# Cross-attention with routed experts: query and output projections as three f16 products in place of f32 operands

## What was changed

Both projections take f16 operands in two parts (first part, and the rest that the rounding left), and sum three products (first by first, first by second, second by first) in PSUM. The weights are scaled by 64 and the weighed values by 16; the scale goes out in the exponential, in the maximum's scale and in the residual sum. ScalarE's copy out of `TR` now makes the first part, and a new VectorE instruction makes the second part from `TR` and the first part; this new instruction, and no longer the copy, frees `TR` and lets the projection start. The full weights are loaded to another place, and split once ahead of the ticks.

```diff
-        wq_sb = projecting[:, 6 * D:8 * D].rearrange("p (c n) -> p c n", c=DC)
-        wo_sb = sb("wo_sb", [P, DC, D])
+        wq_sb = projecting[:, 6 * D:8 * D].bitcast(F16).rearrange("p (a c n) -> p a c n", a=2, c=DC)
+        wo_sb = sb("wo_sb", [P, 2, DC, D], F16)
-        xnT = projecting[:, 4 * D:6 * D].rearrange("p (t c k) -> p t c k", t=2, c=DC)
+        xnT = projecting[:, 4 * D:6 * D].bitcast(F16).rearrange("p (a t c k) -> p a t c k", a=2, t=2, c=DC)
-        atT = sb("atT", [P, DC, P])
+        atT = sb("atT", [P, 2, DC, P], F16)
...
# TensorE: project_q
-                    last = mm(PJ[:, f * 2 * P:(f + 1) * 2 * P], wq_sb[:, c, f * P:(f + 1) * P],
-                              xnT[:, :, c, :], start=c == 0, stop=c == DC - 1, skip_group_check=True)
+                    for n, (xa, wa) in enumerate(PRODUCTS):
+                        last = mm(PJ[:, f * 2 * P:(f + 1) * 2 * P], wq_sb[:, wa, c, f * P:(f + 1) * P],
+                                  xnT[:, xa, :, c, :], start=c == 0 and n == 0, stop=c == DC - 1 and n == 2, skip_group_check=True)
# TensorE: project_out
-                    last = mm(PJ[:, 0:D], atT[:, c, :], wo_sb[:, c, :], start=c == 0, stop=c == DC - 1)
+                    for n, (xa, wa) in enumerate(PRODUCTS):
+                        last = mm(PJ[:, 0:D], atT[:, xa, c, :], wo_sb[:, wa, c, :], start=c == 0 and n == 0, stop=c == DC - 1 and n == 2)
# TensorE, ahead of the ticks
-            pe.wait_ge(wq_in, 32)
+            pe.wait_ge(w_lo, 1)
...
+            pe.wait_ge(w_lo, 2)
# ScalarE: take_xnT, take_atT, expo
-                A(xnT, TR[:].rearrange("p (t c k) -> p t c k", t=2, c=DC), ACT.Copy).then_inc(tr_empty, 1)
+                A(xnT[:, 0], TR[:].rearrange("p (t c k) -> p t c k", t=2, c=DC), ACT.Copy).then_inc(xn_hi, 1)
-                A(atT[:], TR[:, 0:D].rearrange("p (c k) -> p c k", c=DC), ACT.Copy).then_inc(tr_empty, 1)
+                A(atT[:, 0], TR[:, 0:D].rearrange("p (c k) -> p c k", c=DC), ACT.Copy, scale=A_SCALE).then_inc(at_hi, 1)
...
# ScalarE, ahead of the ticks
             act.wait_ge(k_hi, DC)
+            act.wait_ge(wq_in, 32)
+            A(wq_sb[:, 0], wq_in_full, ACT.Copy, scale=Q_SCALE).then_inc(w_hi, 1)
             place_keys(act, kh, 1, range(4))
-            act.wait_ge(wq_in, 32)
+            act.wait_ge(w_lo, 1)
             take_q(0)
...
+            act.wait_ge(wts_in, 64)
+            A(wo_sb[:, 0], wo_in_full, ACT.Copy, scale=Q_SCALE).then_inc(w_hi, 1)
# VectorE: new functions
+            def normed_rest(p):
+                dve.wait_ge(xn_hi, p + 1)
+                V.tensor_tensor(xnT[:, 1], TR[:].rearrange("p (t c k) -> p t c k", t=2, c=DC), xnT[:, 0], ALU.subtract).then_inc(tr_empty, 1)
+
+            def weighed_rest(m):
+                if not tile_there(m):
+                    return
+                dve.wait_ge(at_hi, m + 1)
+                V.scalar_tensor_tensor(atT[:, 1], TR[:, 0:D].rearrange("p (c k) -> p c k", c=DC), A_SCALE, atT[:, 0],
+                                       ALU.mult, ALU.subtract).then_inc(tr_empty, 1)
# VectorE: tick
                 take_max(n, 0)
                 take_max(n, 1)
+                if more and p > 0:
+                    normed_rest(p + 1)
                 normalise(m)
...
                 take_max(n, 4)
                 if par == 0 and (p, "count") in PJ_USE:
                     route((p - 6) // BATCH_PAIRS, 4, count=PJ_USE[p, "count"])
+                take_max(n, 5)
+                weighed_rest(m)
                 if b is not None:
                     route(b, 1)
-                take_max(n, 5)
+                take_max(n, 6)
                 if b is not None:
                     route(b, 2)
-                take_max(n, 6)
                 take_max(n, 7)
# VectorE, ahead of the ticks
+            normed_rest(0)
             dve.wait_ge(wq_in, 32)
+            V.tensor_scalar(bq_sb[:], bq_sb[:], Q_SCALE, None, ALU.mult)
+            dve.wait_ge(w_hi, 1)
+            V.scalar_tensor_tensor(wq_sb[:, 1], wq_in_full, Q_SCALE, wq_sb[:, 0], ALU.mult, ALU.subtract).then_inc(w_lo, 1)
...
+            normed_rest(1)
             dve.wait_ge(wts_in, 64)
+            dve.wait_ge(w_hi, 2)
+            V.scalar_tensor_tensor(wo_sb[:, 1], wo_in_full, Q_SCALE, wo_sb[:, 0], ALU.mult, ALU.subtract).then_inc(w_lo, 1)
# VectorE, after the ticks
                 second_parts(t, t, t, 0)
+                if t == 0:
+                    weighed_rest(TILES - 1)
```

More of the change, by code:

```diff
@@ L27 @@
 KREST = SK - P
-M_SCALE = 16.0
+Q_SCALE, A_SCALE = 64.0, 16.0
+M_SCALE = 16.0 * Q_SCALE
+PRODUCTS = ((0, 0), (0, 1), (1, 0))
 KEY_FIRST, KEY_SECOND, KEY_REST = 0, 122, 244
@@ L148, in bass_xattn_moe @@
         bv_bc = rest[:, 1024:1024 + D]
+        wq_in_full, wo_in_full = (rest[:, at:at + DC * D].rearrange("p (c n) -> p c n", c=DC) for at in (1280, 1792))
         cst = sb("cst", [P, C_ALL])
@@ L250, in bass_xattn_moe @@
         piece_lo = [sem("piece_second_part_gpsimd"), sem("piece_second_part_vector")]
+        w_hi, w_lo = sem("projections_first_part"), sem("projections_second_part")
+        xn_hi, at_hi = sem("normed_first_part"), sem("weighed_first_part")
         init_done = sem("constants_made")
@@ L360, in _ @@
             sp.dma_start(cst[:], cst_in).then_inc(cst_in_s, 16)
-            sp.dma_start(wq_sb, wqT.rearrange("(c p) n -> p c n", p=P)).then_inc(wq_in, 16)
+            sp.dma_start(wq_in_full, wqT.rearrange("(c p) n -> p c n", p=P)).then_inc(wq_in, 16)
             sp.dma_start(bq_sb[:], bq).then_inc(wq_in, 16)
@@ L365, in _ @@
             sp.dma_start(bv_bc, bv.unsqueeze(0).broadcast_to([P, D])).then_inc(wv_in, 16)
-            sp.dma_start(wo_sb[:], woT.rearrange("(c p) n -> p c n", p=P)).then_inc(wts_in, 16)
+            sp.dma_start(wo_in_full, woT.rearrange("(c p) n -> p c n", p=P)).then_inc(wts_in, 16)
             sp.dma_start(wr_sb[:], wr.rearrange("(c p) n -> p c n", p=P)).then_inc(wts_in, 16)
@@ L849, in _ @@
                 tick(n)
-            PRODUCTS = ((0, 0), (0, 1), (1, 0))
             def turn_tokens(t, j, g):
@@ L968, in expo @@
                     act.wait_ge(pv_done, TURNS * (k - 2) + g + 1)
-                A(SX[:, k % 2, g * 4 * P:(g + 1) * 4 * P], ST[turn % 2], ACT.Exp, scale=HD ** -0.5).then_inc(exp_done, 1)
+                A(SX[:, k % 2, g * 4 * P:(g + 1) * 4 * P], ST[turn % 2], ACT.Exp, scale=HD ** -0.5 / Q_SCALE).then_inc(exp_done, 1)
             def take_weighed(m):
@@ L1165, in add_residual @@
                 dve.wait_ge(x2_stored, 16 * m + 16)
-                V.tensor_tensor(x2[:, m % 2, :], PJ[:, 0:D], xr[:, m % 2, :], ALU.add).then_inc(pj_empty, 1)
+                V.scalar_tensor_tensor(x2[:, m % 2, :], PJ[:, 0:D], 1 / (A_SCALE * Q_SCALE), xr[:, m % 2, :], ALU.mult, ALU.add).then_inc(pj_empty, 1)
                 dve.wait_ge(pj_empty, use + 1)
@@ L1388, in _ @@
                 keys_rest(f)
+            normed_rest(0)
             dve.wait_ge(wq_in, 32)
+            V.tensor_scalar(bq_sb[:], bq_sb[:], Q_SCALE, None, ALU.mult)
+            dve.wait_ge(w_hi, 1)
+            V.scalar_tensor_tensor(wq_sb[:, 1], wq_in_full, Q_SCALE, wq_sb[:, 0], ALU.mult, ALU.subtract).then_inc(w_lo, 1)
+            dve.wait_ge(w_lo, 1)
             take_q_rest(0)
```

## The program it belongs to

```python
n = layernorm(x)                                    # (4, 1024, 256)
q, k, v = n @ Wq.T + bq, ctx @ Wk.T + bk, ctx @ Wv.T + bv
attn = softmax(q @ k.T / sqrt(16)) per head         # 16 heads, 154 keys
x = x + (attn @ v) @ Wo.T + bo
n2 = layernorm(x)
top_w, top_idx = top_k(softmax(n2 @ router_w + router_b), 2)
x = x + sum over the two experts of top_w * gelu(n2 @ up.T) @ down.T
```

## Baseline

| | before |
|---|---|
| median of 3 runs | 824.98 us (822.09 to 830.55) |
| profiled execution | 822.32 us, span 820.5 us |
| granted TensorE clock, mean | 0.965 |
| busy: TensorE, VectorE, ScalarE, GpSimd | 730.4, 451.0, 473.7, 483.6 us |
| 100 to 200 us: TensorE, VectorE, ScalarE, GpSimd | 87.66, 73.30, 71.00, 58.68 us |
| 200 to 300 us: TensorE, VectorE, ScalarE, GpSimd | 85.62, 70.15, 64.05, 64.44 us |
| 420 to 820 us: TensorE, VectorE, ScalarE, GpSimd | 379.81, 172.08, 217.50, 239.05 us |

### One profiled run, no edit

One profiled execution on the slowest core, in us unless ns is written; L12 is line 12 of the kernel. 1 busy time (PEld: TensorE's weight loads), 2 busy tenths in 40 slices (PEclk: granted clock), 3 DMA queues, 4 the chain that ended last, 5 costly groups with the idle time before them and its releaser, 6 DMA issues.

```text
span 820.5 us, 20818 instructions
## 1 busy us (share of the span) xinstructions
PE 730.4 (89%) x6130; PEld 523.5 (64%) x6131; DVE 451.0 (55%) x1286; ACT 473.7 (58%) x832; POOL 483.6 (59%) x663
## 2 busy tenths in 40 slices
PE   6698999789888989788499999989999999999994
PEld 4466777567666767566266666655766766776663
DVE  3666777967687757874245653434434444444441
ACT  2167777577576757565357556454664656656441
POOL 7135555467675767486445587666656665566543
PEclk9889999999999999999599999999999999999998
DMA  6524444324442343431488989889988998898982
GB/s 166 97 86 120 132 123 124 113 86 123 124 119 83 105 121 123 94 86 27 122 137 143 151 128 140 119 125 133 146 146 141 134 143 133 140 141 126 171 128 47
DMA packets 225652, 99.41 MB, mean 121 GB/s; under 512 B 175745, under 2 KB 215042, under 8 KB 225570
## 3 DMA queue, kind: packets, MB, share of 16 engines
q1 hardware_dynamic: 208082, 79.82, 46.0%
q0 software_dynamic: 15760, 18.05, 15.3%
q10 hardware_dynamic: 1728, 0.47, 0.5%
HBM read 36.70 MB, written 18.03 MB: 67 GB/s over the span
## 4 chain that ended last, share of the span: by engine, by line
PE 42%; DMA 20%; issue 9%; DVE 9%; POOL 8%; SPq 5%; ACT 5%; POOLq 1%; ACTq 0%; DVEq 0%
PE banks L870 11%; PE banks L884 10%; DMA out_dram<-projecting,ids 9%; PE banks L721 6%; DMA out_dram<-hi,ids 4%; DMA out_dram<-lo,ids 3%; PE banks L672 3%; DVE mx L1134 2%; PE banks L685 2%; SPq L397 2%; POOL list_dram L530 2%; POOL gate L498 2%; PE banks L709 2%; SPq L400 2%; PE banks L731 2%
## 5 line engine op out<-in xcount | busy, mean ns | idle before, releaser
L870 PE MATMUL banks<-W,projecting 128*128 x852 | 199.8, 385 | 4.9 <-issue 4.8
L884 PE MATMUL banks<-W,SX 128*128 x1704 | 197.9, 273 | 2.0 <-DVE projecting L1434 1.3
L884 PEld LDWEIGHTS banks<-W,SX 128*128 128x128 f16 x1704 | 166.3, 98 | 37.2 <-issue 3.7
L1427 DVE SCALAR_TENSOR_TENSOR area<-SX,area 128x512 f16<-128x512 f32 x142 | 98.5, 694 | 157.0 <-ACT area L1074 155.4
L1134 DVE TENSOR_REDUCE mx<-banks 128x2 f32<-128x308 f32 x256 | 115.2, 472 | 67.7 <-PE banks L685 65.4
L498 POOL TENSOR_TENSOR gate<-gate 128x1 f32<-128x1 f32 x182 | 80.4, 442 | 114.2 <-DMA out_dram<-projecting,ids 31.6
L870 PEld LDWEIGHTS banks<-W,projecting 128*128 128x128 f16 x852 | 84.2, 99 | 94.7 <-issue 13.5
L1070 ACT ACTIVATE SX<-banks 128x512 f32<-128x512 f32 x142 | 84.6, 596 | 62.6 <-PE banks L870 59.8
L721 PE MATMUL banks<-SX,W 128*34 128x128 f32 x1536 | 109.9, 281 | 9.8 <-DVE attn L1156 5.1
L969 ACT ACTIVATE SX<-banks 128x512 f32<-128x512 f32 x160 | 91.8, 596 | 43.9 <-PE banks L709 43.6
L721 PEld LDWEIGHTS banks<-SX,W 128*34 128x34 f32 x1536 | 79.7, 114 | 35.1 <-issue 16.7
(11 more groups left out here) (157 smaller groups left out, 1023.6 us busy)
## 6 DMA issues: line engine op xcount, KB each, us to landing
hi<-experts_dram SPq DMA_DIRECT2D x32, 256.0 KB, 3.2
lo<-experts_dram SPq DMA_DIRECT2D x32, 256.0 KB, 3.3
area<-area SPq DMA_DIRECT2D x192, 32.0 KB
projecting<-x_dram SPq DMA_DIRECT2D x16, 256.0 KB, 2.9
xr<-x_dram SPq DMA_DIRECT2D x32, 128.0 KB
out_dram<-x SPq DMA_DIRECT2D x32, 128.0 KB
n_dram<-n SPq DMA_DIRECT2D x32, 128.0 KB
SX<-area SPq DMA_TRANSPOSE x142
```

The lines of the kernel that those rows point to most:

```text
L870: last = mm(UP[par][u], xgT[:, par, xa, c, :], W16[:, bass.ds(v + (at + wa * PIECE), PIECE)], start=c == 0 and n == 0, stop=c == DC - 1 an ...
L884: last = mm(Y[:, 0:D], hT[slot][:, k // 4, ha, k % 4], W16[:, bass.ds(v + (at + wa * PIECE), D)], start=k == 0 and n == 0, stop=k == F // ...
L1427: V.scalar_tensor_tensor(hN[slot][:, u, 1], hh[:, par, u * 512:(u + 1) * 512], H_SCALE, hN[slot][:, u, 0], ALU.mult, ALU.subtract).then_in ...
```

## Expected

The prediction took TensorE, in program order, to pace the attention stage: 1.2 us a pair over about 13 pairs, 16 us, some 3 us hidden, 1 us for weights, stated as about +13. Expected: 837 us, 826 to 847 (8 in 10).

## On the chip

Change in run time: +2.0%.

| | before | after |
|---|---|---|
| median | 823.54 us (817.66 to 830.55, 4 runs) | 837.75 us (833.96 to 841.28, 4 runs) |
| ratio | | 1.0196, 95% interval 1.0111 to 1.0281 |
| profiled execution, span | 822.32, 820.5 us | 839.79, 838.0 us |
| busy: TensorE, VectorE | 730.4, 451.0 us | 722.3, 470.3 us |
| granted clock, mean | 0.965 | 0.957 |

The change made the kernel slower by 2%. TensorE is busy for 8.1 us less and VectorE for 19.3 us more. The ratio is that of fast runs, without the one of 830.55 us before, and so not quite the quotient of the two medians.

The account below looks back on a forecast made before the run.

Parts of the forecast that it names:

- a cost of 16 us spread over all pairs of ticks: Attention stage: each pair of ticks grows by 1.2 us, over about 13 of the 16 pairs, 16 us.
- Shorter products: Both projections: six f16 products take 0.70 us against 0.86; 64 groups save 11 to 13 us of TensorE, mostly on path.
- The wait for VectorE in every tick: Output projection: second part behind a maximum costs 0.44 us; start 0.75 us later, less 0.2 saved, tick grows 0.5 us.
- The wait for the normed tokens: Query projection, even ticks: second part costs some 0.69 us; start 0.6 us late, 0.4 given back; even ticks grow 0.7 us.
- 1.2 us a pair: Growth of an odd and an even tick together: 0.5 us and 0.7 us.
- The start: Ahead of the ticks: preparing the weights adds 1 us.
- What hides: Last ticks, following GpSimd's list scatters, hide their growth; pairs that end waiting for the packed queries hide some 3 us.

## Afterwards

### Why the total came out as forecast, and the reasons did not

The forecast was 837 us and the kernel took 837.75, but that was luck: a cost of 16 us spread over all pairs of ticks did not occur, and one of 10.6 us in three ticks, with 3.3 us at the start where 1 was forecast, stood in its place. (The forecast's own terms, 16 less 3 plus 1, add up to 14 us, not to the 13 it states.) Below, a tick is called quiet when it has no routing work and no long wait.

- **Shorter products: the size right, part of it off the path.** Six f16 products of 256 columns were put at 0.70 us against 0.86 for two f32 ones. On the chain of waits those of the query projection take 0.67 to 0.69 us at full clock (0.83 us from the first start to the last end). With the query projection changed alone, quiet even ticks fell to 11.15 us, from 11.5 to 11.6 before. The forecast had most of the saving on the path; the output projection of an odd tick is not on it, and odd ticks did not get shorter.
- **The wait for VectorE in every tick: there, but on the path in even ticks alone.** The forecast added 0.5 us to each tick, because the second part of the weighed values stands behind a score maximum and TensorE waits for it. TensorE did wait, 0.41 us in a quiet tick. But the chain of an odd tick runs through ScalarE's queue, from the copy of the turned values over two layer norms and two exponentials to the next weighing, and the output projection stands beside it. Odd ticks took 8.82 us, against 8.7 to 8.8 before. The failed step is that a late start of the projection makes the tick longer: it was taken from TensorE's high busy share, and not from the chain of such a tick. In an even tick the output projection is on the chain, and the wait costs 0.35 us there (1.97 us from VectorE's maximum to the score product behind the projection, 1.62 before); the shorter query products, 0.44 us, pay for it.
- **The wait for the normed tokens: read from the wrong tick.** The forecast let the query projection start 0.6 us late, since the second maximum ended 0.15 us before the transposes did. That order was read in an odd tick; the projection runs in even ticks, and there the transposes wait 0.46 us for ScalarE, so VectorE has room for the second part. The query projection follows the transposes without a wait (95.94 us, second part done at 95.88). Even ticks took 11.50 us, not 0.7 us more than the 11.5 to 11.6 of before. So hardly anything of the 1.2 us a pair, the forecast's 16 us, occurred.
- **Missed: the three ticks that place a batch's list entries on VectorE.** This is the main cause of the measured loss. Ticks 12, 20 and 28 took 12.12, 13.69 and 13.16 us before and 16.67, 17.45 and 15.44 with the change, 10.6 of the 13.2 us by which the attention stage ends later. In them VectorE works without a gap through a chain of small routing steps; before the change the output projection ran on TensorE beside that chain, and now it waits for a second part behind it, 3.18 us in tick 12. With the second parts left out in these ticks, and the weighed one in the routing ticks right ahead of them too, the three took 39.7 us together (39.0 before, 49.6 with the change), and the ratio to the kernel before fell from 1.0196 (1.0111 to 1.0281) to 1.0065 (1.0028 to 1.0101); up to 4 us of that fall may be the start, which was earlier in this kernel's profile. With only the weighed second part left out in the three ticks the ratio was 1.0104 (1.0064 to 1.0143). The output projection changed alone gave 1.0182 (1.0099 to 1.0266), the query projection alone 1.0008 (0.9972 to 1.0044).
- **It is VectorE's work there, not only its order.** Moving the weighed second part ahead of the list positions gave back 1.6 us of the 10.6: the projection was early again, but VectorE's queue was as full, and TensorE waited 2.19 us for the maxima behind the positions instead.
- **Half clock adds to it.** After the 3.18 us wait the granted clock was 0.51 for 5 us. From the score product behind the output projection to the next tick's first maximum it took 6.06 us (172.07 to 178.13); in the kernel with the query projection alone, at a clock of 1.00, 4.33 us (163.20 to 167.53). So some 1.7 us of the 4.55 in tick 12 are the clock's. The Trainium skill says of this gate, in "TensorE: Matmul & The Clock Gate", section "What's actually happening", that "the default state is throttled, and activity releases the throttle"; the trace agrees, with 0.04 us of TensorE's work in the 3.2 us of the wait ahead of the stretch at 0.51. Half clock is not new with the change: in tick 20 of the kernel before, too, the granted clock was 0.62 on average from 254.0 to 258.5 us.
- **The start: right in kind, too small in this execution.** The forecast gave 1 us for preparing the weights. The first maximum came 2.41 us later and tick 0 took 0.85 us more: TensorE waited 2.53 us for the split of the output weights, which it needs only two ticks later, and ran at a clock of 0.50 behind it. With that split moved behind tick 0, 3.2 us came back. But this loss is not steady: with the split left in its place and only the weighed second part left out in ticks 12, 20 and 28, TensorE waited 2.52 us and ran at a clock of 1.00, and tick 0 ended at 40.99 us, against 40.94 before and 44.20 with the change.
- **What hides: right in kind.** The last ticks follow GpSimd's list scatters in both kernels (41.95 and 42.46 us from tick 29 to the first gather), and the pairs whose first scores waited for the DMA that packs their queries absorbed 3.4 us in ticks 13 to 19, where waits of 1.82 and 1.93 us were gone after the change.

Three things stay open: what the split at the start costs by itself, without the clock behind it; what makes up the ratio of 1.0065 that is left without the second parts in the routing ticks; and the 4.2 us of the expert stage, which are within what that stage scatters between kernels with the same program.

### What to carry to other kernels

Work moved from a busy engine to one with an idle share on average is paid where that engine has no gap: look for the few stretches (here three of 33 ticks) in which it runs a serial chain, and price the move there. Read the order of the work in the very tick that the change touches, since even and odd ticks had other holes, and follow the chain of a quiet tick of each kind to see whether the step that becomes late is on it. A new wait of some microseconds on TensorE can cost more than itself: here half clock behind a wait of 3.2 us cost some 1.7 us more.

### What the runs showed of the hardware

A VectorE step on 64 columns with both inputs in SBUF took 0.23 us alone and 1.07 us when it was issued 0.17 us behind the start of a GpSimd subtraction of 1.16 us (167.90 to 169.06; the step ended at 169.14): it ended right behind the other engine's instruction. The Trainium skill says in "SBUF — State Buffer", section "Who interferes with whom", that a VectorE instruction with two SBUF inputs contends with a GpSimd instruction that reads SBUF and that the later one blocks; the trace agrees, 1.07 against 0.23 us. In the kernel before and after the change a cast of the same chain took 0.76 to 0.77 us where it was issued 0.42 us behind the start of that subtraction, and again ended right behind it; where the subtraction was done by then, with the weighed second part ahead of the list positions, the cast took 0.17 us.
